# Layer 0: the cross attention of each batch inside the turns of the linear attention

**Profile.** How to read it: one execution, slowest core, us unless ns; L and a number is a source line. 1 busy time by engine, 2 the same in 40 slices (tenths; PEclk the granted TensorE clock), 3 DMA queues, 4 the chain that set the end, 5 groups by cost and what they waited for, 6 DMA issues and landing times. The chain is left out here.

```text
span 462.1 us, 6541 instructions; the slowest of 8 cores (450.9 to 462.1 us)
## 1 busy us (share of the span) xinstructions
PE 333.2 (72%) x2294; PEld 226.4 (49%) x2294; DVE 208.3 (45%) x707; ACT 132.4 (29%) x295; POOL 77.7 (17%) x98
## 2 busy tenths in 40 slices
PE   2899988794186873737767758599867675775896
PEld 1578764573063552413242436488632453343585
DVE  4856677567746623684542054212256323205000
ACT  3365636541011241001320231212123421122541
POOL 1411121000003000001003000184221004000393
PEclk9999999655567996675996868979978976675999
DMA  7950000000000008910000000990071000000200
GB/s 193 294 196 2 1 1 2 0 0 1 2 0 1 1 1 228 344 66 0 0 1 1 1 0 6 150 204 12 1 297 67 2 0 2 0 0 1 93 0 11
DMA packets 11504, 25.24 MB, mean 55 GB/s; under 512 B 968, under 2 KB 8400, under 8 KB 10192
## 3 DMA queue, kind: packets, MB, share of 16 engines
q1 hardware_dynamic: 11472, 24.83, 19.3%
HBM read 24.63 MB, written 0.20 MB: 54 GB/s over the span
## 5 line engine op out<-in xcount | busy, mean ns | idle before, releaser
L1575 PE MATMUL psum<-L_ffn_hT,experts_L_ffn 128*128 128x256 f32 x192 | 51.6, 416 | 2.3 <-DVE L_ffn_hidden L1649 2.0
L1575 PEld LDWEIGHTS psum<-L_ffn_hT,experts_L_ffn 128*128 128x128 f32 x192 | 39.6, 210 | 10.3 <-issue 3.8
L1563 PE MATMUL psum<-L_ffn_hidden,experts_L_ffn 128*128 128x256 f32 x128 | 32.0, 389 | 6.3 <-POOL L_ffn_hidden L1521 4.9
L1563 PEld LDWEIGHTS psum<-L_ffn_hidden,experts_L_ffn 128*128 128x128 f32 x128 | 24.8, 195 | 10.6 <-POOL L_ffn_hidden L1521 5.3
L1649 DVE TENSOR_TENSOR L_ffn_hidden<-L_ffn_gate,psum 128x512 f32<-128x512 f32 x17 | 11.7, 688 | 35.4 <-ACT L_ffn_gate L1611 35.3
L130 DVE TENSOR_TENSOR x<-x,psum 128x512 f32<-128x512 f32 (+1 forms) x8 | 4.4, 552 | 51.3 <-PE psum L1598 39.1
L1521 POOL TENSOR_TENSOR L_ffn_hidden<-L_ffn_hidden,L_ffn_spread 128x512 f32<-128x512 f32 x16 | 20.0, 1267 | 37.7 <-DMA L_ffn_spread<-scratch 28.7
L1007 DVE TENSOR_REDUCE L_attn_nmax<-psum 128x16 f32<-128x2048 f32 x9 | 20.5, 2288 | 9.8 <-PE psum L782 5.2
L1527 POOL TENSOR_TENSOR L_ffn_hidden<-L_ffn_hidden,L_ffn_spread 128x512 f32<-128x512 f32 x16 | 19.7, 1266 | 13.6 <-DMA L_ffn_spread<-scratch 13.6
L1611 ACT ACTIVATE L_ffn_gate<-psum 128x512 f32<-128x512 f32 x17 | 10.2, 597 | 40.8 <-PE psum L1575 40.8
L952 ACT ACTIVATE L_attn_p<-psum 128x1024 f32<-128x1024 f32 x18 | 17.4, 1021 | 12.2 <-PE psum L810 12.2
(11 more groups left out here) (440 smaller groups left out, 678.8 us busy)
## 6 DMA issues: line engine op xcount, KB each, us to landing
experts_L_ffn<-in_L_ffn_experts SPq DMA_DIRECT2D x4, 1536.0 KB, 17.5
L_ffn_spread<-scratch SPq DMA_DIRECT2D x8, 512.0 KB, 12.7
experts_L_ffn<-in_L_ffn_experts SPq DMA_DIRECT2D x4, 1024.0 KB, 10.4
w_L_attn<-in_L_attn SPq DMA_DIRECT2D x1, 1360.5 KB, 9.7
x<-in_x SPq DMA_DIRECT2D x4, 256.0 KB, 6.3
experts_L_ffn<-in_L_ffn_experts SPq DMA_DIRECT2D x4, 256.0 KB, 6.4
L_ffn_spread<-scratch SPq DMA_DIRECT2D x1, 1024.0 KB, 4.7
w_L_xattn<-in_L_xattn SPq DMA_DIRECT2D x1, 833.0 KB, 17.4
```

Of the source, the lines that this page charges most:

```text
L1563: last = pe.matmul(y_ps, piece(n, j, parts - 1), hidden[:, n % RING, j, :], start=not started, stop=(n == steps - 1 and j == PAIR - 1))
L1575: last = pe.matmul(up_ps(n, i)[:, j * S:(j + 1) * S], piece(n, j, i), hT[:], start=True, stop=True)
```

**Old kernel.**

| | before |
|---|---|
| time, median of 2 runs | 465.26 us (464.25 to 466.28) |
| the profiled execution: its own time | 463.75 us |
| its span on the slowest core | 462.1 us (cores 450.9 to 462.1) |
| granted TensorE clock, mean by core | 0.808 to 0.826 |
| busy of the span: PE / PEld / DVE / ACT / POOL | 72% / 49% / 45% / 29% / 17% |
| first masked score copy of layer 0's attention | 19.40 us |
| last one begins (turn 7) | 63.88 us |
| context transposes begin | 69.81 us |

**Reference program.**

```python
x = x + _L0_attn_ref(_layernorm(x), Wq, Wk, Wv, Wo, norm_w)          # causal linear attention, 8 heads of 16
x = x + _L0_xattn_ref(_layernorm(x), ctx, ctx, mask, Wq, bq, Wk, bk, Wv, bv, Wo, bo)
...
# linear attention, per head:  o = (q k^T * causal) v ;  o = o / rms(o) * norm_w ;  y = o Wo
# cross attention, one head:   s = (x Wq + bq)(ctx Wk + bk)^T / sqrt(128), masked ;  y = softmax(s)(ctx Wv + bv) Wo + bo
```

**Patch.** Each batch's cross attention becomes part of the turns: its input, scores and exponentials come in turn b + 5, its probabilities' transposes, output and addition in turn b + 6 (`X_IN`, `X_OUT`). The context, keys, values, map and bias are made in turns 1, 2 and 3. All its PSUM tiles lie in banks 0 to 3, those of the diagonal scores, so that waits are added in both directions. The pair of batches as the unit of a pass, and the second buffer of all its intermediates but the normalised input, are gone. The root chain of the attention's output and that of the layer norm scales of the duo before are one chain over 36 columns. The largest and smallest values are reduced in the same step as the addition.

```diff
-    CROSS, TT, PREPARE = ALL // DUO, DUO * T, ALL
-    EARLY = DUO * T * (CROSS - 1)
+    DUOS, TT = ALL // DUO, DUO * T
...
-        x_h, x_hT = sb("x_h", [P, 2, TT, P]), sb("x_hT", [P, 2, TT * P])
+        x_h, x_hT = sb("x_h", [P, 2, T, P]), sb("x_hT", [P, S])
...
-        x_s, x_p, x_pT = sb("x_s", [P, 2, TT, C]), sb("x_p", [P, 2, TT, C]), sb("x_pT", [C, 2, TT * P])
+        x_p, x_pT = sb("x_p", [P, T, C]), sb("x_pT", [C, S])
+        x_s, keep, penalty = sb("x_s", [P, T * C]), sb("keep", [P, T * C]), sb("penalty", [P, T * C])
...
+        X_IN, X_OUT = 5, 6
...
-        def x_hT_ps(c):
-            return ps[:, 6 + c % 2, :]
...
+        x_hT_ps, x_pT_ps, x_y_ps, x_s_ps = ps[:, 0, 0:S], ps[0:C, 1, 0:S], ps[:, 2, 0:S], ps[:, 3, 0:T * C]
...
@@ TensorE @@
                 def diagonal_turn(b):
                     pe.wait_ge(s_ready, T * b)
...
+                    if b > X_IN:
+                        pe.wait_ge(x_hT_ready, b - X_IN)
+                        pe.wait_ge(x_s_step, 2 * (b - X_IN - 1) + 1)
+                    if b > X_OUT:
+                        pe.wait_ge(x_pT_ready, b - X_OUT)
+                        pe.wait_ge(x_tail_step, x_tail_steps * (b - X_OUT - 1) + T)
...
                 def x_input_turn(c):
+                    pe.wait_ge(x_h_ready, T * (c + 1))
+                    pe.wait_ge(s_ready, reads(c + X_IN))
+                    pe.wait_ge(x_hT_ready, c)
...
-                in_turns(pe, [(-PREPARE - 2, x_score_turn, CROSS), (-PREPARE - 3, x_probs_turn, CROSS),
-                              (0, state_turn, ALL), (0, diagonal_turn, ALL), (1, input_turn, ALL), (-1, rows_turn, ALL),
-                              (-PREPARE, context_turn, 1), (1, project_turn, ALL), (-PREPARE - 1, map_turn, 1), (-PREPARE - 1, x_input_turn, CROSS),
-                              (-2, columns_turn, ALL), (-PREPARE - 1, values_turn, 1), (0, output_turn, ALL), (-2, final_turn, ALL),
-                              (-PREPARE - 3, x_output_turn, CROSS)])
+                in_turns(pe, [(0, state_turn, ALL), (0, diagonal_turn, ALL), (1, input_turn, ALL), (-1, rows_turn, ALL), (1, project_turn, ALL),
+                              (-X_OUT, x_probs_turn, ALL), (-X_IN, x_input_turn, ALL), (-1, context_turn, 1), (-2, map_turn, 1), (-3, bias_turn, 1),
+                              (-2, columns_turn, ALL), (0, first_output_turn, ALL), (-X_IN, x_score_turn, ALL), (-X_OUT, x_output_turn, ALL),
+                              (-1, keys_turn, 1), (-2, values_turn, 1), (0, second_output_turn, ALL), (-2, final_turn, ALL)])
...
@@ ScalarE @@
+                in_turns(act, [(1, input_turn, ALL), (-1, rows_turn, ALL), (1, project_turn, ALL),
+                               (-X_OUT, x_probs_turn, ALL), (-X_IN, x_input_turn, ALL), (-1, context_turn, 1), (-2, map_turn, 1), (-3, bias_turn, 1),
+                               (-2, columns_turn, ALL), (-1, keys_turn, 1), (0, output_turn, ALL),
+                               (2, lambda b: normal_turn(b) if b > 1 else None, ALL), (-X_IN, x_score_turn, ALL), (-X_IN + 1, x_normal_turn, ALL)])
...
@@ VectorE @@
+                def root_turn(k):
+                    own = Steps(dve, root_step, 1, root_steps(k))
+                    rows = k < DUOS
+                    columns = slice(0 if rows else ROWS, ROWS + TT if k > 0 else ROWS)
+                    if rows:
+                        dve.wait_ge(squared, DUO * (k + 1))
+                        dve.wait_ge(on_ready, k)
+                        own.done(dve.tensor_reduce(var[:, 0:ROWS], sq[:, k % 2, :, 0:D], X, ALU.add))
+                        own.done(dve.tensor_scalar(den[:].unsqueeze(2), sq[:, k % 2, :, D:E1], 1.0, LN_EPS, ALU.max, ALU.mult))
+                    if k > 0:
+                        dve.wait_ge(tail_step, tail_steps * k)
+                        tiles = slice((k - 1) * TT, k * TT)
+                        for n in range(tiles.start, tiles.stop):
+                            own.done(dve.bn_aggr(net.moments[:, n, :], net.stats[:, n, :]))
...
+                    inverse_root(own, var[:, columns], root[:, columns], tmp[:, columns])
+                    if k > 0:
+                        dve.scalar_tensor_tensor(x_nmr[:], net.mean[:, tiles], -1.0, x_rstd, ALU.mult, ALU.mult).then_inc(x_centred, 1)
...
-                in_turns(dve, [(-PREPARE - 2, x_score_turn, CROSS), (-PREPARE - 3, x_final_turn, CROSS), (-PREPARE - 4, x_ends_turn, CROSS),
-                               (0, state_turn, ALL), (0, diagonal_turn, ALL), (-PREPARE, early_scales_turn, 1), (-1, rows_turn, ALL),
-                               (-PREPARE, mask_turn, 1), (-PREPARE - 1, values_turn, 1), (-2, final_turn, ALL), (-PREPARE - 1, late_scales_turn, 1)])
+                in_turns(dve, [(0, state_turn, ALL), (0, lambda b: diagonal(b, 0), ALL), (0, mask_turn, 1), (0, lambda b: diagonal(b, 1), ALL),
+                               (-2, lambda b: root_turn(b // DUO) if b % DUO == 0 else None, DUO * (DUOS + 1)), (-2, values_turn, 1),
+                               (-X_IN, x_score_turn, ALL), (-X_OUT, x_final_turn, ALL), (-2, final_turn, ALL)])
```

More of the change, by code:

```diff
@@ L225, in lane, with reads @@
             return slice(32 * i, 32 * i + 32)
+        def reads(turn):
+            return T * min(turn + 1, ALL)
         o_ps, oTT_ps, onT_ps, y_ps = ps[:, 4, :], ps[:, 5, :], ps[:, 5, :], ps[:, 5, :]
@@ L253, in _, with rows_turn @@
                 make_constants(pool, net, made)
-                for b in range(ALL):
+                def rows_turn(b):
                     duo = b // DUO
@@ L258, in _, with scaled_turn, doubled_turn @@
                     if duo > 1:
-                        pool.wait_ge(rms_step, rms_steps * (duo - 1))
+                        pool.wait_ge(root_step, root_steps(duo - 1))
                     pool.tensor_tensor(sq[:, duo % 2, rows], raw[:, duo % 2, rows], raw[:, duo % 2, rows], ALU.mult).then_inc(squared, 1)
+                def scaled_turn(b):
                     if b % DUO == DUO - 1:
-                        pool.wait_ge(rms_step, rms_steps * (duo + 1))
+                        duo = b // DUO
+                        pool.wait_ge(root_step, root_steps(duo + 1))
                         pool.wait_ge(onT_psum, duo)
[L264 to L268, removed]
+                        pool.tensor_tensor(on[:], raw[:, duo % 2, :, 0:D], rms.unsqueeze(2).to_broadcast([P, ROWS, D]), ALU.mult).then_inc(on_ready, 1)
+                def doubled_turn(_):
+                    pool.wait_ge(ctx_ready, 1)
+                    for j in range(2):
+                        pool.tensor_copy(net.ctxT2[:, :, j * C:(j + 1) * C], net.ctxT[:, 0:B * C].rearrange("p (b c) -> p b c", c=C)).then_inc(doubled, 1)
+                in_turns(pool, [(-1, rows_turn, ALL), (-1, scaled_turn, ALL), (-3, doubled_turn, 1)])
                 pool.wait_ge(doubled, 2)
@@ L322, in project_turn, with products, first_output_turn @@
                     pe.matmul(kq_ps[:, S:2 * S], w["Wq"], hT[:], start=True, stop=True).then_inc(kq_psum, 1)
[L324 to L330, removed]
+                def products(b, g, t):
+                    for j in range(J):
+                        last = pe.matmul(o_ps[32 * j:32 * j + 32, g * S + t * P:g * S + (t + 1) * P], v1[:, b % 2, t, g * J + j, :],
+                                         sT[:, t, g * J + j, :], start=(t == 0), stop=(t == 0 or g == G - 1))
+                    return last
+                def first_output_turn(b):
                     pe.wait_ge(oT_ready, b)
@@ L334, in output_turn, with second_output_turn @@
                     for g in range(G):
-                        products(g, 0)
+                        products(b, g, 0)
+                def second_output_turn(b):
                     pe.wait_ge(state_ready, b + 1)
@@ L341, in output_turn @@
                     for g in range(G):
-                        last = products(g, 1)
+                        last = products(b, g, 1)
                     last.then_inc(o_psum, 1)
@@ L363, in context_turn, with keys_turn @@
                     pe.wait_ge(net.loaded["ctx"], 16)
-                    pe.wait_ge(net.loaded["L0_xattn"], 16)
-                    pe.wait_ge(s_ready, T * ALL)
-                    for n in range(ALL * C // P):
+                    pe.wait_ge(s_ready, reads(1))
+                    for n in range(4):
                         last = pe.transpose(ctx_ps[:, n * P:(n + 1) * P], net.ctx[:, n, :], ident)
                     last.then_inc(ctx_psum, 1)
+                def keys_turn(_):
+                    pe.wait_ge(net.loaded["L0_xattn"], 16)
                     pe.wait_ge(ctx_ready, 1)
-                    pe.matmul(x_k_ps, wx["Wk"], net.ctxT[:], start=True, stop=True).then_inc(x_kv_psum, 1)
-                    pe.matmul(x_v_ps, wx["Wv"], net.ctxT[:], start=True, stop=True).then_inc(x_kv_psum, 1)
+                    pe.matmul(x_k_ps, wx["Wk"], net.ctxT[:], start=True, stop=True).then_inc(x_k_psum, 1)
```

(85 more changed lines are left out.)

111 lines of the change are left out of this document (44 added, 67 removed).

**Forecast.** TensorE was taken as full in the turns, serial rounds through three engines as the limit behind them: turn 8 near 81 us plus 33 us ends at 114 us, against 113.9 us before; hence 464.5 us, range 457 to 473 us.

**Effect.** The kernel now needs 1.8% more time.

| | before | after |
|---|---|---|
| time, median | 465.83 us (10 runs, 462.1 to 467.29) | 473.48 us (11 runs, 472.29 to 483.03) |
| ratio to before, 95% interval | | 1.0182 (1.0150 to 1.0213) |
| the profiled execution: its own time | 463.75 us | 475.36 us |
| spans of its cores | 450.9 to 462.1 us | 461.1 to 474.1 us |
| turn 1 to turn 7, start of the masked score copies | 38.4 us | 50.7 us on every core |

The change makes the kernel slower: its median is 7.7 us higher, and the ratio is 1.0182. The interval excludes no change; whether the loss is over or under 2% it leaves open.

What follows compares the result with a forecast made beforehand.

Steps and rivals of the forecast that it cites:

- 6 us for 6.9: Turns 1 to 3: moving the preparation of keys and values into an already full TensorE was estimated to add 6 us.
- about the same off the stretch after turn 7: Behind turn 7: moving the preparation away was to save about the 6 us it adds in turns 1 to 3.
- Cross attention in turns 5 to 7: Batches 0 to 2 start cross attention in these turns, lengthening them by about 6.5 us together, vector work included.
- Turn 8 began: Start of turn 8, after the lengthened turns: forecast near 81 us instead of 68.5 us.
- Six single-batch rounds: Behind the attention: serial rounds, 8 us for turn 8, 5 to 6 for turns 9 and 10, 4.5 for others; 33 us.
- the central case: Cross attention at full clock: a batch needs some 1.7 to 2 us of TensorE, half of the slow window's time.
- the rival way: From turn 8 on: TensorE at half clock, each round 1.5 to 2 us longer, 476 us; over 2% slower had chance 0.10.

**Why the prediction was wrong.**

I had forecast no change, 464.5 us with a range of 457 to 473 us. The kernel takes 473.5 us, 7.7 us more than before, a ratio of 1.0182. A turn is one batch's step through the linear attention; the stage has eight, 0 to 7, and ends with the last reduction of the cross attention.

**Main cause.** The preparation of keys and values was moved from turns 8 and 9, where most of it filled a wait of TensorE, into turns 1 to 3, where TensorE sets the pace. The kernel before with that move alone took 471.7 us, a ratio of 1.0143 where the whole change has 1.0182. Turns 1 to 7 grew from 38.4 to 45.3 us, and from turn 7's masked score copy (VectorE's copy of the attention scores out of PSUM) to the last reduction the time went from 50.1 to 50.3 us. The prediction had the cost nearly right, 6 us for 6.9. The step that failed is the one that said "about the same off the stretch after turn 7": nothing came off. There the first cross pass waits for VectorE's scale chain and ScalarE's normalisation, and its input reaches TensorE about 11 us behind the start of turn 7's copy (11.5 us with the preparation in its old place, 11.1 us without). The trace of before showed it: the input's transposes stood only 0.26 us behind TensorE's last product, because the preparation had just used up the wait. An in-order engine that looks busy there is busy in someone else's shadow.

Only the product of the values, 1.96 us, stood behind those transposes. Taking it away let the projection after it start up to 1.1 us earlier, but with the wait bare the clock fell earlier too, 9 to 10 us behind turn 7's copy instead of 20 to 23 us, and the projection took 2.05 us instead of 1.16 us. Fill-in products in the wait kept the clock some 3 us longer and the kernel stayed at 471.5 us. What would come off if the clock held through the projection and the scores, no run shows. Nor does one show what the changed kernel would take with a free preparation: with most of its products cut the turns took 3.1 us less, but the time, 472.2 us, has too wide an interval.

**Cross attention in turns 5 to 7, priced at 6.5 us together.** Too low: it costs about 9 us on a core that keeps its clock and 12.5 us on one that loses it. The turns up to the start of turn 7 cost 5.4 us of it. Turn 7, which took 5.5 us before, takes 9.0 us on the first kind and 12.5 us on the second. Two things were left out. All cross tiles lie in the PSUM banks of the diagonal scores, so that TensorE waits 1.93 us in turn 7 (for VectorE's copy of them, as the code and the times say), and no input or projection of a next batch is left to fill the time. And VectorE's list (root chain of 36 columns, scores, addition, statistics) fills turn 6, 8.57 of 9.15 us, where the turn took 5.60 us before; TensorE's scores for turn 7 wait 0.65 us for its addition. That VectorE's list sets the length of turn 6, and not TensorE's added products, is argued and not shown. Turn 8 began at 83.8 us on a core of the first kind and at 87.7 us on one of the second, not at 81; by the same mark, TensorE's first product of the turn, it began at 69.3 us before, not at the 68.5 us of the prediction.

**Six single-batch rounds, 33 us in sum, 4.5 us for a plain one.** A round is one batch's way through TensorE, ScalarE and VectorE behind the attention. The mechanism was right, the size was not: 36.3 to 36.8 us in sum and 5.74 us for a plain one. I had taken TensorE's durations at full clock for the central case and left the half clock to the rival way, though the trace of the kernel before had the clock at 0.50 in this stretch. Every core is at 0.50 from 93 us on at the latest, apart from some 4 us on two of them, so that no run shows a plain round at full clock. That the chain through three engines sets the round, and not TensorE's work, a run shows: with the input transposed a turn ahead and two buffers the plain round fell to 3.87 us at the same clock, turns 1 to 7 took 3.1 us less, and the kernel took 468.2 us. That single batches cost more than pairs another shows: with all eight single-batch rounds behind the attention the stretch from turn 7's copy on took 56.6 us, where four paired passes with the same early preparation took 50.3 us, and the kernel 478.5 us.

**The rival way, half clock from turn 8 on and 476 us.** Nearest in time, but not as the cause. On three cores the clock fell as early as turn 7. Two products into an unused bank kept the full clock through turn 7 on all eight cores, took 4.1 us off the stretch on the three cores that had lost it, and left the kernel at 473.4 us. The half clock of the later rounds was there in the kernel before as well; what it costs the single-batch rounds no run separates.

The Trainium skill, "TensorE: Matmul & The Clock Gate", section "Part 1: The HAM clock gate (the "warmup" mystery)", says that half rate is the default and that activity releases it, and that the place of the transition varies between runs of one kernel. For the first speaks that two fill-in products kept the clock through turn 7. Against a simple reading of it speaks the kernel before, where TensorE's records are busy for all 10.00 us from 90 to 100 us and the granted clock stays at 0.50; their ends are modelled. The second this case shows between cores, not between runs: in one execution of the changed kernel the clock fell in turn 7 on cores 0, 2 and 5 alone.

In balance: the early preparation costs about 6.5 us. The cross attention in the turns, with its single-batch rounds, adds 1.8 us by the medians, with intervals that overlap (1.0123 to 1.0163 and 1.0150 to 1.0213). It is the difference of two larger amounts. On a core that keeps its clock, turns 5 to 7 cost about 9 us and the stretch from turn 8 on is 8.3 us shorter (36.3 us for 44.6), where the prediction had 6.5 us and, beside the preparation's 6 us, 6.4 us. That the two amounts came out nearly equal, as forecast, was luck: both were mis-sized.

**What to carry to other kernels.**

Before work is moved off a stretch, ask what the engine would do there without it: follow the next instruction back to its own releaser, here a chain on VectorE, and take as gain only what that releaser leaves. Moving work ahead pays only into turns where its engine waits, and a list of turns in which one engine has no gap has no such place. When a pipeline of pairs becomes one of single items, price the round as the chain from engine to engine at the clock that stretch really has, and keep the steps of one item in different turns.

**What the runs showed of the hardware.**

The clock's fall differs between cores that run the same program: in the profiled execution of the changed kernel it fell between 78 and 93 us of the span, and on two cores it was back at 1.00 for some 4 us and fell again. Three of the cores lost it right behind a wait of TensorE of 1.93 us, the other five had the same wait and kept it. Fill-in products held it in two places of this kernel, but not for long: two wide products in that wait kept it on all eight cores until 86 to 92 us, and four wide products in a wait of 5 us kept it some 3 us longer, and it fell all the same. A stage that gained 4.1 us on the three cores where it was longest left the time of the kernel unchanged; such a gain has to be shown on the time of the whole kernel.
